# Order of the weight loads and place of the constant fills in a fused attention and expert kernel

**Trace summary.** How to read it: one execution, slowest core, us unless ns; L and a number is a source line. 1 busy time by engine, 2 the same in 40 slices (tenths; PEclk the granted TensorE clock), 3 DMA queues, 4 the chain that set the end, 5 groups by cost and what they waited for, 6 DMA issues and landing times. The chain is left out here.

```text
span 1203.1 us, 19496 instructions
## 1 busy us (share of the span) xinstructions
PE 1050.3 (87%) x5364; PEld 546.8 (45%) x5365; DVE 774.4 (64%) x2296; ACT 497.6 (41%) x1042; POOL 404.0 (34%) x770
## 2 busy tenths in 40 slices
PE   5998699999999999998666641399999999999995
PEld 2442233333333333332466541166666666666663
DVE  4777699899899989991275544155555555555552
ACT  2552277777777777777211120022222222222221
POOL 4558133333333333332305426222222222222222
PEclk9996599999999999999886655599999999999998
DMA  3779556666555444400386433122222322222222
GB/s 97 250 239 249 133 127 132 131 131 147 125 116 116 82 99 81 81 20 20 102 282 208 166 113 117 57 36 45 45 47 46 47 44 44 44 47 46 45 46 26
DMA packets 102395, 121.22 MB, mean 101 GB/s; under 512 B 26352, under 2 KB 81776, under 8 KB 102320
## 3 DMA queue, kind: packets, MB, share of 16 engines
q1 hardware_dynamic: 89024, 102.55, 33.9%
q0 software_dynamic: 13296, 17.77, 8.8%
HBM read 70.27 MB, written 49.63 MB: 100 GB/s over the span
## 5 line engine op out<-in xcount | busy, mean ns | idle before, releaser
L682 ACT ACTIVATE b_prob<-b_prob_ps 128x512 f32<-128x512 f32 (+3 forms) x768 | 319.6, 502 | 112.7 <-PE b_prob_ps L726 109.0
L638 DVE CUSTOM_DVE_ANT_0 b_max_ps<-b_max_ps,b_mask_max 128x256 f32<-128x256 f32 (+3 forms) x512 | 245.6, 500 | 29.5 <-PE b_max_ps L708 29.4
L726 PE MATMUL b_prob_ps<-b_q_st,b_k_st 99*128 99x512 bf16 (+3 forms) x768 | 241.4, 330 | 19.9 <-DMA b_q_st<-b_max_rows 10.0
L708 PE MATMUL b_max_ps<-b_k_st,b_q_st 96*128 96x512 bf16 (+3 forms) x768 | 248.5, 345 | 4.7 <-ACT a_v L245 1.4
L596 POOL TENSOR_SCALAR_AFFINE_SELECT b_prob<-b_prob 128x128 f32<-128x128 f32 x512 | 142.4, 294 | 308.2 <-ACT b_prob L682 295.2
L1398 POOL DMA_INDIRECT out_dram<-e_y,e_token x71 | 110.7, 1560 | 325.1 <-DVE e_y L1452 313.7
L641 DVE TENSOR_REDUCE b_neg_max<-b_max_ps 128x1 f32<-128x512 f32 x256 | 175.9, 687 | 19.0 <-PE b_max_ps L708 17.5
L747 PE MATMUL b_acc_ps<-b_prob,b_v_aug 128*32 128x512 f32 (+3 forms) x1536 | 164.4, 501 | 0.0
L708 PEld LDWEIGHTS b_max_ps<-b_k_st,b_q_st 96*128 96x128 bf16 x768 | 74.8, 99 | 158.1 <-DVE b_neg_max L638 68.7
L1505 PE MATMUL e_g_ps<-w_sb,e_rowsT 128*128 x284 | 135.4, 600 | 0.3 <-issue 0.3
L1505 PE MATMUL e_a_ps<-w_sb,e_rowsT 128*128 x284 | 133.5, 592 | 0.0
(11 more groups left out here) (163 smaller groups left out, 1082.5 us busy)
## 6 DMA issues: line engine op xcount, KB each, us to landing
w_sb<-in_L_ffn_W SPq DMA_DIRECT2D x11, 1024.0 KB, 12.0
e_rows<-slot_rows SPq DMA_DIRECT2D x72, 129.0 KB, 2.1
ctx_cols<-b_ctx_out SPq DMA_DIRECT2D x16, 512.0 KB
q_parts<-a_part_q SPq DMA_DIRECT2D x8, 768.0 KB, 4.0
k_parts<-a_part_k SPq DMA_DIRECT2D x8, 768.0 KB, 4.8
b_q_st<-q_parts SPq DMA_DIRECT2D x16, 384.0 KB, 4.8
b_k_st<-k_parts SPq DMA_DIRECT2D x16, 384.0 KB, 7.9
a_x<-in_L_attn_x SPq DMA_DIRECT2D x8, 512.0 KB, 5.1
```

Of the source, the lines that this page charges most:

```text
L638: nc.vector.tensor_tensor_reduce(scores, scores, mask_max[:, HALF - width:HALF], -1.0, -MASKED, ALU.add, ALU.min, to).then_inc(max_done, 1)
L682: nc.scalar.activation(prob[n % NP][:, 0:width], prob_ps[n % NS][:, 0:width], ACT.Exp, scale=SCALE).then_inc(prob_ok, 1)
L708: nc.tensor.matmul(out[:, 0:width], q_st[g % RING][0:STACK, h, i * P:(i + 1) * P], k_st[g % RING][0:STACK, h, half * HALF:half * HALF + wi ...
L726: nc.tensor.matmul(prob_ps[n % NS][:, 0:width], k_st[g % RING][0:MAXROWS, h, j * P:(j + 1) * P], q_st[g % RING][0:MAXROWS, h, q0:q0 + widt ...
```

**Timings so far.**

| what | value |
|---|---|
| median of 3 runs | 1202.72 us |
| profiled execution, own time | 1205.11 us |
| its span in the profile | 1203.1 us |
| TensorE (PE) busy | 1050.3 us, 87% |
| VectorE (DVE) busy | 774.4 us, 64% |
| ScalarE (ACT) busy | 497.6 us, 41% |
| GpSimd (POOL) busy | 404.0 us, 34% |
| mean granted clock of TensorE | 0.917 of full speed |

**Task.**

```python
c_kv = layernorm(x) @ W_DKV                      # 64 latent channels
k, v, q = c_kv @ W_UK, c_kv @ W_UV, layernorm(x) @ W_UQ
scores = where(causal, q @ k.T / 4, -inf)        # per head, 1024 x 1024
x = x + (softmax(scores) @ v) @ W_O
xf = layernorm(x)
topw, topi = top_k(xf @ Wr / temp, 2); topw = softmax(topw)
for e in range(8):
    a, g = split(xf @ W1[e] + b1[e])             # 512 + 512
    out += ((a * silu(g)) @ W2[e] + b2[e]) * weight_of(e)
x = x + out
```

**Modification.** W1 and W2 pieces are issued behind the rows of maxima of the quad before, one turn of the loop later than they were. The fills with ones, for the two value tiles and the four k stacks, were done by GpSimd at the head of its attention part. Now one of the six is done in each of the projection's steps 0 to 5, between the inverse root and the subtractions. The value tiles move to memory that lives from the start.

```diff
             def step(n, c, left):
                 if left >= 2:
                     inverse_root(n + 2)
+                    if n < stacks.ONES:
+                        pool.wait_ge(rstd_ok, n + 3)
+                        stacks.ones(n)
+                        pool.wait_ge(stacks.ones_ok, n + 1)
                 for s in range(2):
...
+        self.v_aug = [sb(f"b_v_aug{w}", [P, QT, QUAD, HD, 2]) for w in range(2)]
...
+    ONES = 2 + RING
+
+    def ones(self, n):
+        tiles = [tile[:] for tile in self.v_aug] + [tile[STACK:P, :, :] for tile in self.k]
+        self.nc.gpsimd.memset(tiles[n], 1.0).then_inc(self.ones_ok, 1)
...
             for g in range(NQUAD + 2):
                 if EARLY_STACKS <= g + 1 < NQUAD:
                     load(g + 1)
-                if g < EXPERTS:
-                    sp.dma_start(w1_sb[:, g, :, :], w1[g].rearrange("(c p) n -> p c n", p=P)).then_inc(loaded, 16)
-                elif g < EXPERTS + FC_EARLY:
-                    f = g - EXPERTS
-                    sp.dma_start(w2_early[f][:], w2.rearrange("e (f p) n -> f p e n", p=P)[f]).then_inc(loaded, 16)
                 if 0 <= g - 1 < NQUAD:
                     w = (g - 1) % RING
                     sp.wait_ge(rows_ok, g)
                     for n in range(PARTS):
                         sp.dma_start(q_st[w][STACK + n:STACK + n + 1, :, :].rearrange("o h (t n) -> o (h t) n", n=P),
                                      max_rows[(g - 1) % 2][n * HT:(n + 1) * HT, :]).then_inc(rows_in[w], 16)
+                if 1 <= g <= EXPERTS:
+                    sp.dma_start(w1_sb[:, g - 1, :, :], w1[g - 1].rearrange("(c p) n -> p c n", p=P)).then_inc(
+                        loaded, 16)
+                elif EXPERTS < g <= EXPERTS + FC_EARLY:
+                    f = g - 1 - EXPERTS
+                    sp.dma_start(w2_early[f][:], w2.rearrange("e (f p) n -> f p e n", p=P)[f]).then_inc(loaded, 16)
                 if g >= 2:
                     store(g - 2)
...
         def _(pool):
-            for n, tile in enumerate(v_aug + k_st):
-                nc.gpsimd.memset(tile[:] if n < 2 else tile[STACK:P, :, :], 1.0).then_inc(ones_ok, 1)
-                pool.wait_ge(ones_ok, n + 1)
+            pool.wait_ge(ones_ok, stacks.ONES)
```

More of the change, by code:

```diff
@@ L398, in __init__ @@
         self.v = [sb(f"b_v_in{w}", [P, QT, QUAD * HD]) for w in range(2)]
+        self.v_aug = [sb(f"b_v_aug{w}", [P, QT, QUAD, HD, 2]) for w in range(2)]
         self.const0 = life.enter_context(nc.semaphore("b_const0"))
         self.const_ok = life.enter_context(nc.semaphore("b_const_ok"))
+        self.ones_ok = life.enter_context(nc.semaphore("b_ones_ok"))
         self.ok = [life.enter_context(nc.semaphore(f"b_stack_ok{w}")) for w in range(RING)]
@@ L502, in attention_phase @@
         ident, mask_max, q_st, k_st, v_in = stacks.ident, stacks.mask_max, stacks.q, stacks.k, stacks.v
-        const_ok, stack_ok, v_in_ok = stacks.const_ok, stacks.ok, stacks.v_ok
-        v_aug = several(sb, 2, "b_v_aug", [P, QT, QUAD, HD, 2])
+        v_aug = stacks.v_aug
+        const_ok, stack_ok, v_in_ok, ones_ok = stacks.const_ok, stacks.ok, stacks.v_ok, stacks.ones_ok
         prob = several(sb, NP, "b_prob", [P, HALF])
@@ L514, in attention_phase @@
         acc_ps = ps("b_acc_ps", [P, HALF])
-        ones_ok = sem("b_ones_ok")
         v_aug_ok = sem("b_v_aug_ok")
```

**Effect.** New time over old: 1.0052, so slower.

The changed kernel takes 1209.74 us (median of 6 runs, 1208.08 to 1214.25) against 1203.02 us of the kernel before in the same comparison (1202.17 to 1204.20). The ratio is 1.0052, with a 95% interval of 1.0035 to 1.0070: slower by 6.7 us. The profiled execution has a span of 1209.2 us, where that of before had 1203.1.

What follows compares the result with a forecast made beforehand. Attention was taken as bound by TensorE, keeping any gain ahead of it. Earlier rows, less the delay of the early stacks, save 4 to 7 us, at most 9.4; 5.2 taken gives 1197.5 us, between 1194.5 and 1201.0.

Steps and rivals of the forecast that it cites:

- The weights behind the rows: Between projection and attention: both W1 transfers queue behind the rows of maxima, which land near 134 us; 7 us saved.
- Attention keeps what the first probabilities bring: In attention: bound by TensorE, 99% busy from 200 to 300 us, so it keeps the gain made ahead of it.
- It fits, and TensorE is not held: In the projection's steps: GpSimd's work rises from 6.3 to 9.8 us in a 10.5 us period, without holding TensorE.
- The early stacks: In SyncE's queue during projection: loads start up to 2.9 us later, shifting the rows; saving becomes 4 to 7 us.
- The counter-case: In the projection: four k memsets delay subtractions and stores, 2.9 us per step, 11.6 against 5 saved; 1209 us; slower 0.04.

**Why the prediction was wrong.**

**What the forecast said.** 1197.5 us, 5.2 us less than before. It added a gain from the weights, at the first probability matmul, and took a small loss from the fills, as a later start of the loads of the q and k stacks. Measured were 1209.7 us, slower by 6.7 us. In what follows, the first maxima are TensorE's first matmuls of the attention, whose reduced results come back as three rows by DMA; the first probability matmul waits for these rows.

**The weights behind the rows: right in kind, a little too large.** The forecast gave 7 us for the new order by itself, with the rows landing near 134 us, and 4 to 7 us with the delay by the fills. With the weights moved alone, the first probability matmul starts at 135.9 us instead of 141.0, 5.1 us earlier; its wait for the rows falls from 9.4 to 3.8 us, and the kernel is faster, ratio 0.9952 (0.9930 to 0.9975). The stack ahead of the rows took 13 us from its first issue (122.2) to its last landing (135.1) and not the forecast's 10.5.

**Attention keeps what the first probabilities bring: right.** The start shifted by -5.1 us with the weights alone and by +6.0 us in the changed kernel; the last probability matmul shifted by -6.5 and +5.4 us.

**"It fits, and TensorE is not held": this step failed.** It compared a sum with a period: 9.8 us of GpSimd's work in a projection step of 10.5 us. It put the fills' effect on VectorE and on TensorE's clock at nothing; they cost 15.6 us in the projection. The sum is right, and the inverse roots were in fact never late. What it left out is what the delayed instructions run into. The fill of 3.5 us pushes GpSimd's two subtractions back by 2.4 us (48.33 to 50.73 us), so that both, not one, now run while VectorE normalises the next chunk, with the end of the fill before them. VectorE's instructions then wait for GpSimd's one after the other: 836, 2282, 2204 and 401 ns, and the group takes 5.5 us instead of 3.2. That was to be seen in the trace before: the same group took 3.22 us there, with a single instruction of 2255 ns among three of 397, while GpSimd subtracted.

**The main cause of the outcome.** The fills in the projection delay VectorE's normalising, TensorE idles for 2.6 us twice, and after both its clock falls to 0.50, for about 13 us the first time. The projection ends 15.6 us later (first maxima at 116.2 us instead of 100.6). With only the fills moved the kernel is slower, ratio 1.0083 (1.0053 to 1.0112), and its first probabilities start 10.9 us late. With the same fills in the same steps, but behind the normalising, the first maxima start at 102.4 us and the ratio is 0.9981 (0.9959 to 1.0003). TensorE's part is told apart as well: with idle matmuls put into the wait, VectorE was as late in four steps, but the clock stayed at 1.00 and the first maxima started at 109.7 us. Of the 15.6 us of the changed kernel, the two steps with a late VectorE account for 4.5 and the two stretches at the fallen clock for 11.2 (6.2 and 5.0); a smaller wait of 0.4 and a start 0.5 us earlier cancel. With the clock kept up VectorE is late four times and not twice, which costs 9 us; that is why only 6.5 us were regained by it.

**Where the rest went.** 15.6 us are lost in the projection and 6.0 arrive at the first probabilities. The wait of 9.4 us for the rows, which stood behind the projection in any case, took up the difference. The weights alone gave -5.1 and the fills alone +10.9; their sum, +5.8, is close to what both together gave (+6.0), closer than it had to be, for the projection lost 12.8 us in the one profile and 15.6 in the other.

**The early stacks.** The forecast let the loads of the first stacks of q and k start up to 2.9 us later. They started 11.3 us later (96.03 against 84.78 us), because the steps ahead of them were longer; the stack of quad 2 followed with 9.7 us (131.53 against 121.79).

**The counter-case.** The strongest way to the other side was priced at 1209 us and had a chance of 0.04: four steps longer by 2.9 us each, through late subtractions and stores. The total came out near that, but by another road: in the changed kernel TensorE waited for no store; two steps were long because VectorE was late, and the two stretches behind them because of the clock.

**Left open.** In the profiles, the part between attention and the experts takes 182 to 192 us from its first matmul to the first one of the experts: 181.6 and 182.8 us in the two profiles of the first chip, 185.1 to 191.7 in the four of the second. It is why I compare the ends of attention beside the medians; what makes it vary was not tried.

**What to carry to other kernels.**

Before work is moved into an engine's free time, lay its new timeline over those of the engines that share something with it: an instruction that took 2255 ns among neighbours of 397 ns in the old trace already said that VectorE waits there for GpSimd. Whether the sum fits the period is only the first question; the second is what the delayed instructions now overlap, and the third whether a short new idle time of TensorE costs it its clock. And a gain ahead of a wait for a DMA is first eaten by that wait: with idle matmuls in the wait for VectorE, 6.5 us earlier maxima gave 1.9 us at the end of attention.

**What was unexpected of the hardware.**

The clock of TensorE fell after an idle time of only 2.56 us between matmuls, in a stretch of otherwise dense work, and stayed at 0.50 from 56 to 69 us although TensorE was busy all of that time. With only the fills moved it fell even after 1.52 us and was at 0.50 from 86 to 94 us. After idle times of 0.82 us (idle matmuls put into the wait) and 0.91 us (fills behind the normalising) it stayed at 1.00.

VectorE's and GpSimd's instructions took turns: a fill that only writes held up a normalising instruction (836 ns and not 397) just as the subtractions did, and three instructions of VectorE in a row each waited for exactly one of GpSimd's.

The fallen clock partly cured its own cause. In the changed kernel the step behind the slow one had its normalising group at 1.37 us, with no collision, since TensorE's slowness had moved the engines apart; with the clock kept up by idle matmuls all four groups took 5.47 or 5.48 us.
